# Broadcasting the k row by two DMAs through memory instead of four TensorE transposes per group

### What does this kernel compute?

```python
feat_proj = jnp.einsum('bnh,oh->bno', feats, fc_w) + fc_b
q = jnp.einsum('bnh,oh->bno', feat_proj, q_w) + q_b
k = jnp.einsum('bnh,oh->bno', feat_proj, k_w) + k_b
logits = q + jnp.swapaxes(k, 2, 1)
masked = logits + (1.0 - adj_mat) * NEG_INF
masked = jnp.where(masked >= 0, masked, LEAKY_SLOPE * masked)
atten = jax.nn.softmax(masked, axis=-1)
x = jnp.einsum('bnm,bmh->bnh', atten, feat_proj) + feats
# second layer, on x: q, k, v projections, 8 heads
logits = jnp.einsum('bhqd,bhkd->bhqk', q, k) / np.sqrt(DK)
logits = logits + jnp.log(jnp.clip(adj, ADJ_MIN, None))[:, None, :, :]
out = jnp.einsum('bhqk,bhkd->bhqd', softmax(logits), v)
out = layer_norm(x + out @ Wo.T + bo)
```

### Which lines change?

From the third group on, the k columns of a group (512 values of 4 bytes) are stored to a scratch row in memory, and that row is loaded back to all 128 partitions as `k_row`. Both DMAs are issued by the sync engine at the end of its iteration, behind the load of x; the second waits for the first and for the logits that read the `k_row` of the group before. The first two groups keep the transposes, which now write to the score banks `s_ps[0]` and `s_ps[1]`. VectorE makes the logits after `normalise` and `lower_OT` of the group before instead of ahead of them, and waits for `k_row` there. The sync engine's loop is written out, and ScalarE's and VectorE's order in the start-up changes slightly.

```diff
 BANK_USES = [
     [("K1", 0), ("Q0", 0), ("V0", 0), ("V1", 0), ("AG1", 1), ("fp1", 2), ("fp3", 2)],
-    [("K0", 0), ("Q1", 0), ("ET", 1), ("AG0", 1), ("fp0", 2), ("fp2", 2), ("kb", 2)],
+    [("K0", 0), ("Q1", 0), ("ET", 1), ("AG0", 1), ("fp0", 2), ("fp2", 2)],
 ]
...
+            def broadcast_k(u):            # sync engine
+
+                sp.wait_ge(drained["fp3"], u.n + 1)
+                at_least(sp, k_loaded, 16 * (u.n - 2))
+                sp.dma_start(k_rows[u.parity].rearrange("g n -> n g"), fp[u.parity][:, :, D + 1],
+                             allow_slow_non_contiguous=True).then_inc(k_stored, 16)
+                sp.wait_ge(logit_ready, u.n)
+                sp.wait_ge(k_stored, 16 * (u.n - 1))
+                sp.dma_start(k_row[:, :, :], k_rows[u.parity].partition_broadcast(P)).then_inc(k_loaded, 16)
...
                 if (t + 3).exists():
                     load_adj(t + 3)
                     load_xT(t + 3)
+                if (t + 2).exists():
+                    broadcast_k(t + 2)
...
-            iteration(Group(0, 0))
-            iteration(Group(0, 1))
-            with loop(sp, 1, T // 2 - 2) as b:
-                iteration(Group(b, 0))
-                iteration(Group(b, 1))
-            for b in range(T // 2 - 2, T // 2 + 1):
-                iteration(Group(b, 0))
-                iteration(Group(b, 1))
+            for t in range(T + 2):
+                iteration(Group(t // 2, t % 2))
...
             def broadcast_k(u):            # TensorE, now for the first two groups alone
 
-                bank = fill("kb", u)
+                bank = s_ps[u.n]
                 pe.wait_ge(drained["fp3"], u.n + 1)
...
                 if t.exists():
                     attend(t, 0)
-                if (t + 2).exists():
-                    broadcast_k(t + 2)
                 if t.exists():
                     transpose_shifts(t, 1)
...
             for g in range(G):
                 project_x(Group(0, 1), g)
+            broadcast_k(Group(0, 1))
             fold_value_bias()
             transpose_atten(Group(0, 0))
             aggregate(Group(0, 0), 0)
             aggregate(Group(0, 0), 1)
-            broadcast_k(Group(0, 1))
...
             def make_logits(u):            # VectorE
 
-                bank = bank_of("kb", u)
+                if u.known and u.n < 2:
+                    rows = s_ps[u.n]
+                    dve.wait_ge(filled["kb"], u.n + 1)
+                else:
+                    rows = k_row[:, :, :].rearrange("p g n -> p (g n)")
+                    dve.wait_ge(k_loaded, 16 * (u.n - 1))
                 v.tensor_scalar(q_eff[:, :], fp[u.parity][:, :, D], logit_bias[:, 0:1], None, ALU.add).then_inc(q_eff_ready, 1)
...
             def iteration(t):
-                if (t + 1).exists():
-                    make_logits(t + 1)
                 if (t + -1).exists():
                     normalise(t + -1, 0)
                     lower_OT(t + -1, 0)
+                if (t + 1).exists():
+                    make_logits(t + 1)
```

More of the change, by code:

```diff
@@ L37 @@
     [("fp1", 0), ("fp3", 0), ("fp1", 1), ("fp3", 1), ("AG1", 0)],
-    [("fp0", 0), ("fp2", 0), ("kb", 0), ("fp0", 1), ("fp2", 1), ("ET", 0), ("AG0", 0), ("kb", 1)],
+    [("fp0", 0), ("fp2", 0), ("fp0", 1), ("fp2", 1), ("ET", 0), ("AG0", 0)],
 ]
@@ L69, in exists, with gat_then_attention @@
         return not self.known or 0 <= self.n < T
-def gat_then_attention(nc, xT, adj, adjT, fc_w, fc_wT, vectors, qk_b, wT, row_vectors, out):
+def gat_then_attention(nc, xT, adj, adjT, fc_w, fc_wT, vectors, qk_b, wT, row_vectors, k_rows, out):
     with ExitStack() as ctx:
@@ L115, in gat_then_attention @@
         q_eff = sb("q_eff", G)
+        k_row = sb("k_row", G, N)
         logit, leaky = sb("logit", G, N), sb("leaky", G, N)
@@ L154, in gat_then_attention @@
         adj_loaded, adjT_loaded = sem("adj_loaded"), sem("adjT_loaded")
-        filled = {name: sem(f"filled_{name}") for name in WHERE}
+        filled = {name: sem(f"filled_{name}") for name in (*WHERE, "kb")}
         drained = {name: sem(f"drained_{name}") for name in WHERE}
@@ L158, in gat_then_attention @@
         mask_ready, clip_ready = sem("mask_ready"), sem("clip_ready")
+        k_stored, k_loaded, logit_ready = sem("k_stored"), sem("k_loaded"), sem("logit_ready")
         q_eff_ready, leaky_ready = sem("q_eff_ready"), sem("leaky_ready")
@@ L394, in scores @@
                 at_least(pe, exp_ready, R * m)
+                if k.known and m == 0:
+                    pe.wait_ge(logit_ready, 2)
                 for s in range(S):
@@ L697, in _ @@
             fn(fcw[0][:, :, 0:D], fcw_in[:, :, :], ACT.Copy).then_inc(fcw_hi_ready, 1)
-            copy_fp(Group(0, 0), 0)
-            copy_fp(Group(0, 0), 1)
             upper_xT(Group(0, 1))
-            copy_fp(Group(0, 0), 2)
-            copy_fp(Group(0, 0), 3)
+            for g in range(G):
+                copy_fp(Group(0, 0), g)
             act.wait_ge(weights_loaded, 16 * len(WEIGHTS))
@@ L707, in _ @@
             copy_fp(Group(0, 1), 1)
-            upper_weights((2,))
             copy_fp(Group(0, 1), 2)
-            upper_weights((3,))
-            copy_fp(Group(0, 1), 3)
             for g in range(G):
                 exp_first_layer(Group(0, 0), g)
+            copy_fp(Group(0, 1), 3)
+            upper_weights((2, 3))
             copy_attenT(Group(0, 0))
@@ L753, in make_logits @@
                 for g in range(G):
-                    last = v.scalar_tensor_tensor(logit[:, g, :], bank[:, g * N:(g + 1) * N],
+                    last = v.scalar_tensor_tensor(logit[:, g, :], rows[:, g * N:(g + 1) * N],
                                                   q_eff[:, g:g + 1], mask[:, g, :], ALU.add, ALU.add)
-                has_drained(last, "kb")
+                last.then_inc(logit_ready, 1)
             def leaky_relu(u):
@@ L762, in max_logits @@
             def max_logits(u):
-                dve.wait_ge(drained["kb"], u.n + 1)
+                dve.wait_ge(logit_ready, u.n + 1)
                 v.tensor_reduce(neg_max0[:, :], logit[:, :, :], AX_X, ALU.max, negate=True).then_inc(max0_ready, 1)
@@ L902, in lower_weights @@
             def lower_weights(n, w):
-                if n == 0:
-                    dve.wait_ge(weights_hi, 5)
+                dve.wait_ge(weights_hi, n + 2)
                 v.scalar_tensor_tensor(w[1][:, :, :], w_in[:, n, :, :], SCALE if n == 0 else 1.0,
@@ L1076 @@
         args.append(nc.dram_tensor(f"in_{name}", a.shape, mybir.dt.from_np(a.dtype), kind="ExternalInput").ap())
+    k_rows = nc.dram_tensor("k_rows", (2, G, N), F32, kind="Internal").ap()
     out = nc.dram_tensor("out", (B, N, D), F32, kind="ExternalOutput").ap()
-    gat_then_attention(nc, *args, out)
+    gat_then_attention(nc, *args, k_rows, out)
     r = run_bass_kernel_spmd(nc, [arrays], core_ids=[0])
```

### What did one profiled run look like?

One profiled execution on the slowest core, in us unless ns is written; L12 is line 12 of the kernel. 1 busy time (PEld: TensorE's weight loads), 2 busy tenths in 40 slices (PEclk: granted clock), 3 DMA queues, 4 the chain that ended last, 5 costly groups with the idle time before them and its releaser, 6 DMA issues.

```text
span 958.1 us, 32582 instructions
## 1 busy us (share of the span) xinstructions
PE 915.3 (96%) x13396; PEld 816.6 (85%) x13396; DVE 699.1 (73%) x1333; ACT 615.4 (64%) x1385; POOL 693.0 (72%) x546
## 2 busy tenths in 40 slices
PE   5799999999999999999999999999999999999884
PEld 5689888888889888889988888988888888888774
DVE  3456877787787787777777787778778778777654
ACT  4466666766667666666666666667666766666552
POOL 1267787777778777778778778777777877777753
PEclk9799999999999999999999999999999999999996
DMA  4011101221211221210222121122111022111101
GB/s 165 23 46 57 60 29 57 66 66 55 66 38 38 66 66 55 66 62 15 66 66 66 55 66 34 42 66 66 55 66 53 24 66 66 59 61 34 32 28 35
DMA packets 33291, 52.57 MB, mean 55 GB/s; under 512 B 2928, under 2 KB 20848, under 8 KB 33264
## 3 DMA queue, kind: packets, MB, share of 16 engines
q1 hardware_dynamic: 33264, 52.19, 16.7%
HBM read 35.40 MB, written 16.78 MB: 54 GB/s over the span
## 4 chain that ended last, share of the span: by engine, by line
PE 90%; DVE 6%; issue 2%; ACT 2%; DMA 0%; POOL 0%; SPq 0%; DVEq 0%
PE f_ps L321 39%; PE a_ps L466 9%; PE s_ps L400 7%; PE s_ps L419 6%; PE o_ps L440 6%; PE f_ps L366 5%; PE a_ps L443 5%; PE a_ps L460 3%; PE s_ps L416 3%; PE f_ps L350 2%; DVE neg_max L784 2%; PE f_ps L357 2%; DVE OT_lo L803 2%; PE s_ps L406 1%; DVE probs L810 1%
## 5 line engine op out<-in xcount | busy, mean ns | idle before, releaser
L979 POOL TENSOR_TENSOR probs<-probs,adj_clip 128x512 f32<-128x512 f32 x252 | 335.0, 1362 | 178.6 <-ACT probs L609 178.6
L784 DVE TENSOR_REDUCE neg_max<-s_ps 128x4 f32<-128x512 f32 x256 | 160.7, 681 | 24.0 <-PE s_ps L400 24.0
L609 ACT ACTIVATE probs<-s_ps 128x512 f32<-128x512 f32 x256 | 135.7, 603 | 40.5 <-PE s_ps L419 40.5
L440 PE MATMUL o_ps<-probs,V 128*32 128x128 f32 x2048 | 105.6, 278 | 5.4 <-DVE scaled L843 2.9
L777 DVE SCALAR_TENSOR_TENSOR x1T<-f_ps,cols,xT_in 128x512 f32<-128x512 f32 x64 | 47.7, 746 | 81.8 <-PE f_ps L366 81.8
L443 PE MATMUL a_ps<-probs,ones 128*32 128x128 f32 x2048 | 104.0, 274 | 0.0
L419 PE MATMUL s_ps<-QT,KT 32*128 32x128 f32 x2048 | 93.3, 296 | 0.0
L819 DVE BATCH_NORM_STATS2 stats<-a_ps 128x6 f32<-128x256 f32 x124 | 47.0, 421 | 58.0 <-PE a_ps L466 58.0
L803 DVE TENSOR_TENSOR OT_lo<-OT,OT_hi 128x512 fp32r<-128x512 f32 x64 | 69.0, 1078 | 27.7 <-ACT OT_hi L586 27.1
L995 POOL TENSOR_TENSOR out_gamma<-scaled,rows 128x512 f32<-128x512 f32 x63 | 81.4, 1293 | 10.6 <-POOL out_sb L1001 3.2
L957 POOL TENSOR_TENSOR xT_lo<-xT_in,xT_hi 128x512 fp32r<-128x512 f32 x62 | 83.3, 1370 | 5.9 <-ACT xT_hi L556 5.9
(11 more groups left out here) (124 smaller groups left out, 2724.0 us busy)
## 6 DMA issues: line engine op xcount, KB each, us to landing
xT_in<-in_xT SPq DMA_DIRECT2D x32, 512.0 KB, 4.5
out<-out_sb SPq DMA_DIRECT2D x63, 256.0 KB, 2.2
adj_in<-in_adj SPq DMA_DIRECT2D x32, 256.0 KB, 2.9
adjT_in<-in_adjT SPq DMA_DIRECT2D x32, 256.0 KB, 2.8
w_in<-in_wT SPq DMA_DIRECT2D x1, 1024.0 KB, 8.1
fcw_nat<-in_fc_w SPq DMA_DIRECT2D x1, 256.0 KB, 2.8
fcw_in<-in_fc_wT SPq DMA_DIRECT2D x1, 256.0 KB, 4.1
rows<-in_row_vectors SPq DMA_DIRECT2D x1, 256.0 KB, 8.8
```

The lines of the kernel that those rows point to most:

```text
L440: mm(o_ps[r * DK:(r + 1) * DK, n], V[:, S * p + s, f0:f0 + DK], probs[:, r, s, o, :], start=True, stop=True)
L609: fn(probs[:, r, :, :, :], s_ps[r][:, :], ACT.Exp).then_inc(exp_ready, 1)
L784: v.tensor_reduce(neg_max[:, r, :], s_ps[r][:, :].rearrange("p (j n) -> p j n", j=S * C), AX_X, ALU.max, negate=True).then_inc(max_ready, 1)
L979: g_.tensor_tensor(probs[:, r, :, :, :], probs[:, r, :, :, :], adj_clip[:, S * p:S * (p + 1), :].unsqueeze(2).to_broadcast([P, S, C, N]), ...
```

### What were the times without the change?

| | |
|---|---|
| median of 3 runs (lowest, highest) | 958.73 us (957.06, 959.85) |
| the profiled execution's own time, and its span | 959.93 us, 958.1 us |
| busy: PE (matmul), PEld (weight load) | 915.3 us (96%), 816.6 us (85%) |
| busy: DVE, ACT, POOL | 699.1 us (73%), 615.4 us (64%), 693.0 us (72%) |
| chain that ended last | PE 90%, DVE 6%, issue 2%, ACT 2%, DMA 0% |
| moved by DMA | 52.57 MB, mean 55 GB/s |
| one iteration, from one load of x to the next (484.25 to 513.08 us) | 28.83 us |

### What was expected?

TensorE, busy 96% of the span, was taken to bound the kernel. A delay of some 4 us, less slack, saved transposes and absorption, left 2.6 us per group over 30 groups: +78 us, 1036 us, range 975 to 1080.

### What happened to the run time?

The kernel now needs 38.9% more time.

| | before | after |
|---|---|---|
| median (lowest, highest) | 958.65 us (957.06, 959.85) | 1333.26 us (1327.87, 1339.07) |
| ratio, 95% interval | | 1.3895 (1.3858 to 1.3931): slower |
| span of the profiled execution | 958.1 us | 1327.1 us |
| PE, DVE, POOL busy | 96%, 73%, 72% | 72%, 47%, 50% |
| mean granted TensorE clock | 0.983 | 0.875 |

The loss is 375 us, 12.5 us for each of the 30 groups whose k goes through memory. The page of the kernel after: the chain that ended last, the groups with most idle time, and the DMA issues.

What follows compares the result with a forecast made beforehand.

Steps and rivals of the forecast that it cites:

- What bounds the kernel, and where the wait would bite: TensorE bounds; late k_row delays VectorE's logits and the output's statistics, 495.3 instead of 491.14 us, and TensorE's product after them.
- the product that was named: TensorE's product that hangs on the output's statistics, at 494.95 us, expected some 4 us late less about 0.5 us slack.
- The landing of the store: The tiny k store, issued behind the load of x, was expected to land behind x, near 489 us.
- The start-up row of a 1 KB load: Profile row cited for the store's landing: a 1 KB load issued behind large ones in the start-up took 6.4 us.
- The load of the row: Loading k_row back, the size of adj, was to take 2.9 us, so the row lands near 492 us.
- The saved transposes: Four transposes per group leave TensorE: 0.65 us, thirty times, at most about 20 us, some only filling VectorE's shift wait.
- the forecast's other side: Both transfers land by 488.8 us, VectorE's 2.81 us idle hides the logits, about 943 us; faster by over 0.3%: chance 0.12.
- forecast of 2.6 us per group: Net loss per group taken over 30 groups, +78 us, lowered from about 3 us for possible absorption.
- 0.5 us of slack: Slack before TensorE's product that hangs on the statistics, subtracted from its delay of some 4 us.
- 0.4 for absorption: Part of the delay that idle time freed by the reordering may absorb: about 3 us per group taken as 2.6.

### Why was the prediction wrong?

The direction was right, the size was not: 1036 us was forecast, with at most 1080, and 1333 us measured. The loss is VectorE's wait for the row, which comes from a store and a load one after the other; ScalarE and TensorE wait behind it in program order. With the same DMAs and VectorE not waiting for their result the kernel took 964.6 us, so the wait is 369 of the 375 us lost. The main cause of its length is the store of k to memory: its 4-byte values lie side by side in 2 KB, and in that form it completes only 10 us after its issue. In forms that completed in 4.4 to 4.6 us the kernel took 1132 and 1136 us, so this is a little over half of the loss; the other 173 us are there with a fast store too.

- **What bounds the kernel, and where the wait would bite: right.** The prediction said that k_row comes too late for VectorE's in-order work, that the output's statistics move behind the logits, and that TensorE stalls with them. VectorE waited 13.0 us per group for the row; the statistics began 2.9 us after its arrival (forecast 3.3). TensorE stopped one step before the product that was named: at the scores, whose Q copy stands behind the exp and the standard deviation on ScalarE.
- **The landing of the store: wrong, the step that failed.** It was expected to land with the load of x ahead of it, about 4.2 us after its own issue. It took 10.2 us in the median (8.9 to 12.5). With the values written 512 bytes apart it took 4.6 us and the kernel 1136 us; with the same 2 KB written as 128 pieces of 16 bytes 4.4 us and 1132 us, landing with x as the prediction had it. So 197 to 202 of the 375 us are this one term, with the load that was about 1 us faster behind it. Issued ahead of the loads, with no packet under way in the 0.9 us before, the store still took 10.5 us; with 512 values cut to 128 it took 8.7. So the queue is not the cause and the number of pieces makes 1.5 us of it; the rest comes with 4-byte values that are written side by side. The start-up row of a 1 KB load that took 6.4 us behind larger ones was a fair witness for the queue, but it was a load; no row of the kernel before showed a store of single values.
- **The load of the row: sized too small.** 2.9 us were taken from the load of adj; it took 4.3 us right after the slow store, and after the fast ones 3.4 us, or 3.1 us for a row that had not just been written.
- **The saved transposes: credited, and worth nothing.** 0.65 us per group were credited, with the remark that some of it only fills the wait for VectorE's shifts. All of it did. With the row's wait taken away, an iteration took 28.43 us against 28.32 before, and TensorE now idled 0.44 us per iteration for the shifts. This also rules out the forecast's other side, 943 us if the row landed by 488.8: even with no wait at all the kernel came to 964.6 us. With the 3.3 us that the forecast itself counted for VectorE, a row at 488.8 gives statistics at 492.1, not by 491.14, so a wait of about a microsecond would have been left.
- **The clock: left out.** After a stall of 9.8 us the granted TensorE clock was 0.50 for the next 5 us, and the scores took 2.09 us instead of 1.17. Useless transposes run inside the stall brought 54.5 us back, 1.9 us per group.

How the terms make the longer iteration: means over the 29 iterations from the third to the last load of adjT, split at the start of the first scores (us, each rounded by itself).

| | adjT to the scores | scores to the next adjT | sum |
|---|---|---|---|
| kernel before | 10.39 | 17.94 | 28.32 |
| after, 16-byte pieces | 14.82 | 19.32 | 34.14 |
| after | 21.34 | 19.65 | 40.99 |
| after, useless transposes in the stall | 21.18 | 17.91 | 39.09 |

The first column is latency: 4.4 us with a store that lands as forecast, 10.9 with the real one. The second holds the slower clock: it grew by 1.4 us with the 16-byte pieces, where the granted clock was 0.61 and 0.54 in the four microseconds after the scores began, and by 1.7 us in the kernel after, where it fell back to its old value once TensorE was kept busy in the stall. So the forecast of 2.6 us per group was too low even for its own store: the kernel with 16-byte pieces lost 5.8 us per iteration and 173 us in all, more than the 121 that the top of the range allowed. Its statistics began 12.2 us after the load of adjT, as forecast. What was missing from the sum is the latency that was taken off again (0.5 us of slack, 0.65 for the transposes, 0.4 for absorption) and the clock.

The Trainium skill, in the specifications of "DMA: Bandwidth & Descriptors", says that the DMA engine does a read-modify-write for pieces under 512 bytes. Every variant here had such pieces; those 512 bytes apart were as fast as the load they queued behind, so being small was not enough to make the store slow. No run here shows the read-modify-write itself. That neighbouring writes hold each other up on the same stretch of memory would fit all four shapes, but it is an inference, and what holds them up stays open: from which distance on the writes are free was not tried.

### What carries over to other kernels?

Before a broadcast moves from an engine to a round trip through memory, add the store's completion and the load from the issue, find the first in-order consumer, and follow the wait through every engine's program order: here a row that came 14 us after the issue of x stopped three engines, while the work saved had been filling an existing wait. Don't write a column of single 4-byte values into one compact row when something waits for it; give each partition a longer run, or test the store's shape by itself. A stall of TensorE can be paid again by a slower clock after it, here with 1.4 to 1.7 us per iteration.

### What did the hardware show that was not expected?

- A store of 512 values of 4 bytes, side by side in 2 KB of memory, completed 10.2 us (median) after its issue. On an empty queue 528 packets had passed within 2 us of the issue, and it still took 10.3 us; three small packets appear in between, at 626.6 to 627.7 us, and whose they are the trace does not say. 128 such values in 512 bytes took 8.7 us, 128 pieces of 16 bytes 4.4, 512 values 512 bytes apart 4.6, the last two behind a load that itself took 4.7 to 4.8.
- In the kernel after, between the last packet and the semaphore (629.9 to 634.6 us), no packet appeared on the 16 DMA engines: the DMA's busy share says nothing of such a wait.
- 76 useless transposes per group, placed inside a stall, made the kernel 4% faster (1333.3 to 1278.8 us), and the part of the iteration behind the stall as short as before the change (17.9 us).
